# Second layer norm of the late rows in three sets, and banks 4 and 5 shared out anew in two draining tiles

### What does this kernel compute?

```python
x = x + _L0_attn_ref(_layernorm(x), ...)                          # causal self-attention with rotary positions, 16 x 256 x 128
x = x + _L0_xattn_ref(_layernorm(x), ctx_1024, ctx_1024, prefix_k, prefix_v)   # 1601 keys and 10 prefix keys
x = x + _L0_ffn_ref(_layernorm(x), wg, shared_w1, shared_w2, expert_w1, expert_w2)
...
def _layernorm(x, axis=-1, eps=1e-05):
    m = jnp.mean(x, axis=axis, keepdims=True)
    v = jnp.var(x, axis=axis, keepdims=True)
    return (x - m) / jnp.sqrt(v + eps)
...
    scores = jnp.einsum('bqh,bkh->bqk', query, k_all)
    attn = jax.nn.softmax(scores, axis=-1)
    return jnp.einsum('bqk,bkh->bqh', attn, v_all)
...
    logits = x.astype(jnp.float32) @ wg.T
    gates = jax.nn.softmax(logits, axis=-1)
    w_topk, idx_topk = jax.lax.top_k(gates, TOPK)        # 8 of 64 experts
    rank = jnp.arange(A) - starts[se]
    valid = rank < CAPACITY                               # 160 rows for each expert
    buf = jnp.zeros((NUM_EXPERTS, CAPACITY, H), x.dtype).at[se, rank].set(x[st], mode='drop')
    h = jnp.einsum('ech,efh->ecf', buf, expert_w1)
    ...
```

### What does the change do?

The late rows' second norm is computed on VectorE behind heads 14 (4 columns), 17 (6 columns) and 19 (4 columns), from tiles of its own (`mvl`, `vvl`), and ScalarE waits for the sets in tiles 16, 20 and 26. In tiles 19 and 20 of the first group's drain, the transposed rows and the logits go to bank 4 of PSUM while the ranks stay in bank 5. TensorE's waits for the reading of the ranks ahead of the transposition become waits for the copies out of bank 4, and head 11 waits for a logits' exponential before it writes to bank 4.

```diff
@@ -191,7 +191,9 @@
         ab = sb("ab", [P, LATES])
         rsb = sb("rsb", [P, LATES])
         mrb = sb("mrb", [P, LATES])
-        aq = sb("aq", [P, 2 * STEP])
+
+        mvl = sb("mvl", [P, LATES, 2])
+        vvl = sb("vvl", [P, LATES])
         rs2 = sb("rs2", [P, TILES])
         nm2 = sb("nm2", [P, TILES])
         q2n = sb("q2n", [P, 2, DIM])
@@ -366,6 +368,10 @@
         def q2bank(t):
             return 7 if t in (-1, 0, LATE - 1, LATE) else 4
 
+        def logit(t, lo):
+
+            return 4 if lo >= 2 and LATE < t < LATE + 3 else misc(t, lo)
+
         def misc(t, lo):
 
             return 5 if lo >= 2 and LATE < t < LATE + 4 else 7
@@ -633,6 +639,8 @@
 
                     pe.wait_ge(a_exp, b - 1)
                     wait(pe, a_prT, b - 2)
+                    if b - 2 == LATE // 2:
+                        pe.wait_ge(b_lexp, LATE)
                     for i in range(3):
                         last = tr(ps[:, 4, i * P:(i + 1) * P], pr[:, p, i * P:(i + 1) * P], ident)
                     last.then_inc(a_prTp, 1)
@@ -734,14 +742,19 @@
                     scores(0)
                 if lo <= 3 <= hi:
                     wait(pe, b_x3n, t - 2)
-                    wait(pe, b_rkd, t - 3)
-                    tr(ps[:, other, 0:P], rows[:, (r - 3) % RING, 0:DIM], ident).then_inc(b_x3Tp, 1)
+                    if logit(t, lo) == misc(t, lo):
+                        wait(pe, b_rkd, t - 3)
+                    elif t == LATE + 1:
+                        pe.wait_ge(b_pTc, LATE)
+                    else:
+                        pe.wait_ge(b_lexp, t - 3)
+                    tr(ps[:, logit(t, lo), 0:P], rows[:, (r - 3) % RING, 0:DIM], ident).then_inc(b_x3Tp, 1)
                 if lo <= 1 <= hi:
                     transposed(0)
                     transposed(1)
                 if lo <= 3 <= hi:
                     wait(pe, b_x3T, t - 2)
-                    mm(ps[:, other, 0:EXPERTS], x3s[:, o, :], WG[:, :], start=True, stop=True).then_inc(b_lg, 1)
+                    mm(ps[:, logit(t, lo), 0:EXPERTS], x3s[:, o, :], WG[:, :], start=True, stop=True).then_inc(b_lg, 1)
                 if lo <= 0 <= hi:
                     scores(1)
                 if lo <= 1 <= hi:
@@ -903,7 +916,7 @@
 
             def period(t, r, floor, lo, hi):
                 p, o = r % 2, 1 - r % 2
-                norms = {-2: 2, 6: 3, 14: 4, LATE - 2: 5, 22: 6}
+                norms = {-2: 2, 6: 3, 14: 4, LATE - 2: 5, LATE + 2: 6, LATE + 8: 7}
                 if lo <= -2 and t in norms:
 
                     act.wait_ge(a_norm2, norms[t])
@@ -913,8 +926,8 @@
                 if lo <= 3 <= hi:
 
                     wait(act, b_x3Tp, t - 2)
-                    act.activation(x3s[:, o, :], ps[:, misc(t, lo), 0:P], ACT.Copy)
-                    act.activation(x3T[:, bass.ds((t - 3) * P, P)], ps[:, misc(t, lo), 0:P], ACT.Copy)\
+                    act.activation(x3s[:, o, :], ps[:, logit(t, lo), 0:P], ACT.Copy)
+                    act.activation(x3T[:, bass.ds((t - 3) * P, P)], ps[:, logit(t, lo), 0:P], ACT.Copy)\
                         .then_inc(b_x3T, 1)
                 if lo <= -2:
 
@@ -935,7 +948,7 @@
                 if lo <= 3 <= hi:
 
                     wait(act, b_lmax, t - 2)
-                    act.activation(gt[:, o, :], ps[:, misc(t, lo), 0:EXPERTS], ACT.Exp, bias=nlm[:, o:o + 1],
+                    act.activation(gt[:, o, :], ps[:, logit(t, lo), 0:EXPERTS], ACT.Exp, bias=nlm[:, o:o + 1],
                                    accum_out=gsum[:, o:o + 1]).then_inc(b_lexp, 1)
                 if lo <= 1 <= hi:
                     taken(2, b_pTc)
@@ -1036,9 +1049,9 @@
                     dve.tensor_tensor(qk[:, p, :], rc[:, p, :], rsn[:, p, :], ALU.add).then_inc(a_qk, 1)
                 if lo <= 4 <= hi:
 
-                    if r == 0:
-
-                        dve.wait_ge(a_norm2, k + (b > 12))
+                    if r == 0 and 2 * (b - 4) < LATE:
+
+                        dve.wait_ge(a_norm2, k)
                     dve.wait_ge(a_outp, b - 3)
                     dve.wait_ge(a_x, b - 3)
                     dve.wait_ge(a_ri, b - 3)
@@ -1078,24 +1091,27 @@
                         .then_inc(a_max, 1)
                 if lo <= 4 <= hi:
                     ln2.need(ln2.n, s_x0)
+                    behind = 2 * (b - 4) - LATE
                     for i in range(2):
-                        last = dve.bn_aggr(mv2[:, 2 * r + i, :], st2[:, 2 * r + i, :])
+                        mv = mv2[:, 2 * r + i, :] if behind < 0 else mvl[:, behind + i, :]
+                        last = dve.bn_aggr(mv, st2[:, 2 * r + i, :])
                     ln2.mark(last)
                 if lo <= 2 <= hi:
                     dve.wait_ge(a_exp, b - 1)
                     dve.reciprocal(ri1[:, (r + 2) % STEP, :], sm1[:, (r + 2) % STEP, :]).then_inc(a_ri, 1)
                 if lo <= 4 <= hi:
                     ln2.need(ln2.n)
-                    dve.tensor_scalar(vv2[:, 2 * r:2 * r + 2], mv2[:, 2 * r:2 * r + 2, 1], EPS, None, ALU.add)\
-                        .then_inc(a_stats2, 1)
-                    if r == STEP - 1 and 2 * b >= LATE + 2 * STEP:
+                    mv, vv = (mv2, vv2) if behind < 0 else (mvl, vvl)
+                    at = 2 * r if behind < 0 else behind
+                    dve.tensor_scalar(vv[:, at:at + 2], mv[:, at:at + 2, 1], EPS, None, ALU.add).then_inc(a_stats2, 1)
+                    start = {2: 0, 8: 4, 12: 10}.get(behind)
+                    if start is not None:
 
                         dve.wait_ge(a_stats2, b - 3)
-                        i0 = max(2 * (b - 7), LATE)
-                        here, cols = slice(i0 - 2 * (b - 7), 2 * STEP), slice(i0, 2 * (b - 3))
-                        rsqrt(n2, rs2[:, cols], vv2[:, here], aq[:, here])
+                        here, cols = slice(start, behind + 2), slice(LATE + start, LATE + behind + 2)
+                        rsqrt(n2, rs2[:, cols], vvl[:, here], ab[:, here])
                         n2.need(n2.n)
-                        dve.scalar_tensor_tensor(nm2[:, cols], mv2[:, here, 0], -1.0, rs2[:, cols], ALU.mult, ALU.mult)\
+                        dve.scalar_tensor_tensor(nm2[:, cols], mvl[:, here, 0], -1.0, rs2[:, cols], ALU.mult, ALU.mult)\
                             .then_inc(a_norm2, 1)
 
             def rsqrt(chain, y, v, a):
@@ -1207,7 +1223,7 @@
                     newton_a()
                 if third:
                     wait(dve, b_lg, t - 2)
-                    dve.tensor_reduce(nlm[:, o:o + 1], ps[:, misc(t, lo), 0:EXPERTS], AX.X, ALU.max, negate=True)\
+                    dve.tensor_reduce(nlm[:, o:o + 1], ps[:, logit(t, lo), 0:EXPERTS], AX.X, ALU.max, negate=True)\
                         .then_inc(b_lmax, 1)
                 if prev:
                     newton_y()
```

### What does the profiler show before the change?

How to read it: one execution, slowest core, us unless ns; L and a number is a source line. 1 busy time by engine, 2 the same in 40 slices (tenths; PEclk the granted TensorE clock), 3 DMA queues, 4 the chain that set the end, 5 groups by cost and what they waited for, 6 DMA issues and landing times.

```text
span 645.0 us, 12003 instructions
## 1 busy us (share of the span) xinstructions
PE 568.4 (88%) x3796; PEld 481.5 (75%) x3796; DVE 402.1 (62%) x1721; ACT 301.3 (47%) x810; POOL 408.3 (63%) x392
## 2 busy tenths in 40 slices
PE   4997999999997868999999799999999999999500
PEld 3885777888786755788887466679999999999400
DVE  3896788888987896688878643334444444444326
ACT  2654566666564543666665422224444444444100
POOL 3762047777777777757777777715667677677430
PEclk9999999999998997999999999999999999999855
DMA  8998246666555910333343001139999999999659
GB/s 255 310 217 162 76 131 194 192 188 185 152 161 181 318 45 7 106 107 115 114 159 141 1 18 34 33 111 261 285 299 282 299 295 297 282 308 246 156 160 370
DMA packets 97013, 116.99 MB, mean 181 GB/s; under 512 B 13905, under 2 KB 81810, under 8 KB 96952
## 3 DMA queue, kind: packets, MB, share of 16 engines
q1 hardware_dynamic: 73144, 102.97, 51.4%
q0 software_dynamic: 23808, 13.26, 12.2%
HBM read 84.24 MB, written 49.26 MB: 207 GB/s over the span
## 4 chain that ended last, share of the span: by engine, by line
PE 64%; POOL 11%; DVE 8%; issue 6%; DMA 5%; ACT 3%; SPq 1%; POOLq 0%; DVEq 0%
PE ps L809 16%; PE ps L678 12%; PE ps L704 12%; POOL slots L543 10%; PE ps L819 8%; PE ps L698 6%; DMA out<-yr,tok 2%; PE ps L602 2%; DMA pT<-out 1%; PE ps L799 1%; PE ps L827 1%; DVE rsn L1010 1%; PE ps L628 1%; ACT xn L884 1%; DMA bo_all<-bo 1%
## 5 line engine op out<-in xcount | busy, mean ns | idle before, releaser
L543 POOL DMA_INDIRECT slots<-rows,idx x256 | 250.8, 980 | 103.4 <-issue 76.5
L557 POOL DMA_INDIRECT out<-yr,tok x80 | 124.9, 1561 | 77.5 <-issue 33.5
L809 PE MATMUL ps<-xeT,EWT 128*128 128x160 f32 x768 | 115.0, 299 | 0.4 <-ACT xeT L968 0.4
L809 PEld LDWEIGHTS ps<-xeT,EWT 128*128 128x128 f32 x768 | 106.3, 190 | 0.6 <-ACT xeT L968 0.6
L678 PE MATMUL ps<-KT,q2T 128*128 128x512 f32 (+1 forms) x256 | 103.9, 530 | 0.1
L704 PE MATMUL ps<-V,pT 128*128 128x128 f32 (+1 forms) x832 | 98.2, 275 | 0.0
L704 PEld LDWEIGHTS ps<-V,pT 128*128 128x128 f32 (+1 forms) x832 | 95.4, 192 | 0.0
L1316 DVE TENSOR_TENSOR g<-sil,ps 128x480 f32<-128x480 f32 x64 | 41.9, 655 | 77.5 <-PE ps L809 60.3
L929 ACT ACTIVATE pT<-ps 128x512 f32<-128x512 f32 (+1 forms) x128 | 59.0, 515 | 25.2 <-PE ps L698 23.7
L678 PEld LDWEIGHTS ps<-KT,q2T 128*128 128x128 f32 x256 | 44.6, 194 | 32.7 <-issue 32.7
L947 ACT ACTIVATE pe<-ps,nmx 128x1024 f32<-128x1024 f32 x64 | 59.1, 928 | 15.5 <-DVE nmx L1234 15.2
(11 more groups left out here) (156 smaller groups left out, 908.6 us busy)
## 6 DMA issues: line engine op xcount, KB each, us to landing
EWT<-ew SPq DMA_DIRECT2D x64, 576.0 KB, 5.4
KT<-ctxT SPq DMA_DIRECT2D x16, 800.5 KB
V<-ctxN SPq DMA_DIRECT2D x16, 768.0 KB
slots<-blank SPq DMA_DIRECT2D x2, 3860.0 KB, 33.2
er<-slots SPq DMA_DIRECT2D x16, 482.5 KB, 6.0
out<-zero SPq DMA_DIRECT2D x1, 6464.0 KB, 27.4
slots<-rows,idx POOLq DMA_INDIRECT x256, 2.1
out<-pe SPq DMA_DIRECT2D x8, 256.0 KB, 2.3
```

The lines of the kernel that those rows point to most:

```text
L543: pool.indirect_dma_start(slots, bass.IndirectOffsetOnAxis(ap=idx[:, r, k:k + 1], axis=0), rows[:, r, :], None, bounds_check=last_slot, oo ...
L557: pool.indirect_dma_start(out, bass.IndirectOffsetOnAxis(ap=tok4[:, q % YRING, c:c + 1], axis=0), yr[:, q % YRING, c, :], None, bounds_che ...
L809: last = mm(ps[:, bank + p, j * CAP:(j + 1) * CAP], EWT[:, e % WRING, f0 + j * P:f0 + (j + 1) * P], xeT[:, (e // 4) % 2, at:at + CAP], sta ...
```

### How fast was the old version?

| what | value |
|---|---|
| time, median of 3 runs | 647.78 us (647.0 to 648.62) |
| the profiled execution, its own time | 646.85 us |
| its span in the trace | 645.0 us |
| mean granted TensorE clock | 0.961 of full speed |

### What was expected?

Two engines were taken to bound the late rows' second norm: VectorE from about 228 us, then GpSimd's gapless scatters. 647.8 + 0.5 (first set) + 1.5 (added chain), zero for the banks, gave 649.8 us, range 647.4 to 651.4.

### Faster or slower?

The edit hardly moved the run time (+0.27%).

| | kernel before | kernel after |
|---|---|---|
| time, median (22 runs each) | 647.32 us | 649.38 us |
| span of the profiled execution | 645.0 us | 646.7 us |
| mean granted TensorE clock | 0.961 | 0.96 |

The ratio is 1.0027, with a 95% interval of 1.0018 to 1.0037: slower by about 1.75 us (the two medians alone are 2.06 us apart). In the page of the kernel after, VectorE has 12 instructions and 1.8 us more. Its share of the last chain grows from 8 to 10%.

A forecast was written before the change was run, and what follows sets the result against it.

The forecast's parts named there:

- term of 1.5 us: Chain behind head 17: twelve additional VectorE instructions, 2.5 us, delay tile 19's maximum; PE waits 1.5 us before tile 20's scores.
- Where the delay ends: GpSimd's scatters from tile 18 on: issued without a gap, so whatever delays tiles 18 and 19 moves the whole rest.
- term of 0.5 us for the first set: Set moved behind head 14: head 15 slips 2.5 us, q2n starts at 241.1 instead of 240.57, plus 0.5 us.
- Zero for the banks: Draining tiles: PE's 1.30 us wait for the ranks goes, but VectorE is full from 202.4 to 211 us; zero gain.
- strongest way to the other side: Freed bank shortens draining tiles, added chain falls into slack: 646.2 us; faster by over 0.3% was given 0.10.

### Why was the prediction right, and where it was not?

The forecast was 649.8 us, 2.0 us over the time before: 1.5 us for an added chain of instructions on VectorE, 0.5 us for a set of the norm that was moved, nothing for the banks. Measured were 649.38 us and a ratio that stands for 1.75 us. The main cause is the added chain: it makes tile 19's maximum 2.5 us late, TensorE waits 1.65 us for what depends on it, and GpSimd starts the scatters of tile 18, which run without a gap, 2.0 us later. That the sum came so near owes something to luck, since one term was too small and the other too large by about the same amount.

**The main cause was named right, and its term was a little small.** It is the third chain. The twelve small instructions on VectorE behind head 17 are an addition, since the first set was only moved and the last was only cut shorter. They took 2.5 us (252.54 to 255.01), on an engine that works without a gap until tile 19's maximum. That maximum started 12.61 us after tile 18's, not 10.07, and PE, forecast to wait 1.5 us for the exponentials before tile 20's scores, waited 1.65 us. The kernel before with nothing but such a chain added, on data that nobody reads, took 0.32% more (0.17 to 0.47%), with PE waiting 1.68 us. The whole change took 0.27% more (0.18 to 0.37%).

But the term of 1.5 us was PE's wait alone, and tile 18 was delayed by more: from its maximum to its first scatter it took 30.79 to 30.82 us in the four traces without the chain and 32.57 to 32.72 us in the four with it, about 1.9 us more.

The converse was clear in the trace and not in the times: with the chain gone and the rest of the change kept, PE's wait was gone, and the first scatter of tile 18 came 2.8 us sooner, but the time stayed 0.20% over before (0.07 to 0.34%). With the old banks it was 0.29% with the chain (0.11 to 0.47%) and 0.14% without (0.00 to 0.28%). So adding the chain is shown to cost the time; that taking it out wins all of it back is not.

**Where the delay ends was right.** The forecast said that GpSimd issues from its first scatter of tile 18 to the end of the scatters without a gap, so that a late tile 18 moves the rest. That scatter came 2.02 us later, counted from VectorE's slots of tile 19 of the drain, and the time rose by 1.75 us. The two lines, of the kernel before and of after, are the last scatters: from the first scatter of tile 18 to the start of the last one took 141.94 and 141.96 us, and 141.94 to 141.97 us in all eight traces.

```profile
420.90 0.97 POOL L543 DMA_INDIRECT slots<-rows,idx  x1 [0.31 <-issue]
```

```profile
423.22 0.97 POOL L549 DMA_INDIRECT slots<-rows,idx  x1 [0.30 <-issue]
```

The step holds for a delay and not for a gain. When the scatters end sooner, TensorE can be what comes last at the experts' rows, as in the trace told of under Open.

**The term of 0.5 us for the first set failed.** The prediction took head 15's maxima to slip by 2.5 us and the exponentials behind them to take 1 us. With that set moved alone, q2n (ScalarE's normed rows of tile 18, for which the set is needed) started 34.77 us after VectorE's slots of tile 19 of the drain, against 34.70 before, the first scatter of tile 18 came 0.71 us sooner, and the time was 0.14% over before (0.00 to 0.28%). Two other pairs of kernels that differ in the sets (with the old banks, and with the new) have q2n later by 0.18 and 0.11 us. So the term was about 0.1 to 0.2 us and not 0.5. Both of its parts were smaller: ScalarE started q2n 0.81 us after it had started those exponentials (with the whole change 241.41 to 242.22), and VectorE's slip over head 15 was 2.25 us (head 14's to head 15's maxima took 7.02 us, before 4.77; with the whole change 6.82). So the move gained nothing, as VectorE was full in both places, and cost less than was counted. The scatter came sooner by TensorE's clock and not by the move: tile 18's eight score products took 3.10 us there and 3.87 us before.

**Zero for the banks came true in the sum, but the reason was incomplete.** The forecast was that taking away PE's 1.30 us wait gains nothing, as VectorE is full there and ScalarE copies the next rows behind a head's exponentials. So it was: with the new banks alone the next head's maxima came 5.81 us after VectorE's slots of tile 19 of the drain, before 5.88 us. What it missed is that PE's idle of the two tiles moved and gathered into one piece of 3.79 us. The granted clock of the stretches from 212 to 220 us was 0.59 and 0.55, where it had been 1.00; the levels here are 1.0 for 2.4 GHz and 0.5 for 1.2 GHz. The first table of stretches is of the kernel before, the second of after; the columns are length, busy time and instructions of PE, its weight loads, VectorE, ScalarE and GpSimd, then granted clock, DMA share and GB/s.

```profile
212.00:216.00 4.00, 2.80 (x16) 2.44 (x17) 2.44 (x15) 2.42 (x10) 3.09 (x4) 1.00 1.06 332
216.00:220.00 4.00, 3.88 (x28) 3.31 (x26) 3.86 (x14) 1.86 (x6) 3.08 (x4) 1.00 1.06 295
240.00:244.00 4.00, 2.79 (x12) 2.38 (x13) 2.42 (x11) 1.15 (x3) 2.97 (x4) 0.54 0.06 16
244.00:248.00 4.00, 4.00 (x12) 2.48 (x12) 0.36 (x5) 1.95 (x7) 3.08 (x4) 0.60 0.02 0
```

```profile
212.00:216.00 4.00, 2.30 (x7) 1.94 (x8) 2.25 (x13) 2.42 (x10) 3.08 (x4) 0.59 1.07 311
216.00:220.00 4.00, 4.00 (x16) 3.47 (x15) 3.13 (x10) 0.77 (x2) 3.08 (x4) 0.55 1.12 295
240.00:244.00 4.00, 1.15 (x6) 0.97 (x7) 3.04 (x15) 1.95 (x7) 3.08 (x4) 0.93 0.06 16
244.00:248.00 4.00, 4.00 (x16) 3.02 (x15) 0.98 (x6) 1.95 (x7) 3.08 (x4) 0.64 0.03 1
```

With the new banks alone, head 13's maxima were 1.3 us late from this. From 240 us on the stretches show the opposite: 0.54 and 0.60 before, 0.93 and 0.64 after. From q2n to tile 18's maximum took 7.57 us before (240.57 to 248.14), and 6.34 us both after (242.22 to 248.56) and with the new banks alone. So the delay was made good, and there the first scatter of tile 18 was 0.03 us from its place. The eight traces agree: in the four in which tile 20's products were slow, q2n to tile 18's maximum took 6.19 to 6.39 us, in the other four 6.80 to 7.57 us. Why the second slow stretch is then shorter is not shown.

Nor is such a fall the new banks' alone. The kernel before with the added chain has the old banks and the same slow products in tile 20 (3.73 us). With the old banks the clock fell in three of four traces: there, and one tile earlier in the kernel before (eight products at 206.48 us took 3.51 us) and with three sets (3.45 us). One tile earlier the fall delayed nothing, as head 13's maxima came 22.14 and 22.17 us after those slots, against 22.06 and 22.15 us in the two traces in which neither tile was slow. With matmuls in the idle of the whole change, the products behind it took 1.95 us again and the time did not change (0.28% over before, against 0.27%). The banks cost 0.10%, which is not clear of zero (-0.06 to 0.27%).

**The strongest way to the other side**, that the added chain falls into slack for 646.2 us, did not happen: VectorE had none between head 17 and tile 19's maximum.

**Open.** In one trace of the change without the third chain, TensorE's clock was 0.77 from 366 to 370 us and 0.50 to 374 us; the shared experts' products took 7.51 us there and not 5.42, and PE came last at the first experts' rows. Two kernels with the third chain had slow products there too (four took 3.38 and 3.59 us instead of 1.94), but with their later scatters PE still waited 0.34 and 0.44 us for those rows, so it was hidden. Both kernels with sets behind heads 14 and 19 alone had more executions with a low mean clock: nine and five of twelve at 0.956 or less, against 5 of 55 of the kernel before. These were about 1.6 to 1.8 us longer than the others of the same kernel. Why it falls there in some executions was not tried, so what the moved set and the banks are worth without it stays open: their intervals reach up to 0.28%.

### What carries over to other kernels?

Two errors of opposite sign can make a sum come out, so compare each term with its own row. Splitting a small computation into more sets buys an earlier first result only if the engine has slack where the first set now stands, and it pays the full chain once more for each set: here 2.5 us for 6 columns, as for 8. Before moving such a chain, look for what stands behind it on its own queue (here the maximum that gates ScalarE and then TensorE). A wait that is taken away from TensorE ahead of another wait can make one long idle of two short ones; look at the clock behind it, and at whether the engine that is full notices.

### What did the runs show of the hardware?

- A chain of twelve dependent VectorE instructions took 2.34 to 2.57 us with 4 to 10 columns: 2.34 to 2.54 us with 4, 2.44 to 2.57 with 6, 2.40 to 2.50 with 8, 2.42 and 2.53 with 10. Most of the instructions took 0.16 to 0.17 us, 0.20 us from start to start. The Trainium skill, VectorE: DVE Perf Modes, section "The TRN2 errata — SBUF-src ops pay a fixed extra latency per instruction", says that VectorE's operations that read SBUF pay a fixed extra cost for each instruction, and no constant factor. The trace agrees in that size did not matter: 0.17 us for 128x4 as for 128x8.
- Idle times of TensorE that looked alike had different outcomes. In the kernels with the old banks, behind two idles of 1.30 and 0.53 to 0.54 us, the same eight products took 3.51 and 3.45 us in two traces and 1.95 us in the two others; in these, behind idles of 2.62 and 2.60 us one tile later, they took 3.73 us in one and 1.95 us in the other. Behind one idle of 3.79 or 3.80 us they took 3.73 us in all three traces that have it. After the idle of 4.7 to 4.9 us ahead of tile 18, its eight score products took 2.92 to 3.87 us. The Trainium skill, TensorE: Matmul & The Clock Gate, section "Part 1: The HAM clock gate (the "warmup" mystery)", says that the gate has two levels and that the number of slow matmuls varies from run to run. The traces agree with both: no stretch of 4 us was granted less than 0.50 or more than 1.00, and the same products differ in length from trace to trace.
- GpSimd issued one scatter each 1.28 us (0.97 us and 0.30 us of issue), eight for a tile, so 10.2 us for a tile, against 7.7 us from one tile's slots to the next (278.51 to 286.21 us in the kernel before). From its first scatter of tile 18 it only fell further behind, with no gap in which a delay could vanish.
